# One group of lag instead of two for the convolution in the projection phase

### What is the reference?

```python
# x: 2 x 4096 x 512; the phase in question makes x1, x_conv and v
xn = _layernorm(x, axis=-1)
...
x1 = xn @ w1_w.T + w1_b
x_conv = _silu(_depthwise_conv(x1, conv_w))   # 3 taps along the sequence, per channel
x_ssm = _ssm(x_conv, A, B_ssm, C_ssm, D_ssm)  # h = h * sigmoid(A) + x * B; y = C.h + D * x
v = _silu(xn @ v1_w.T + v1_b)
return x_ssm * v @ w2_w.T + w2_b
```

### Which lines change?

Unit g-1 is now made in group g, and the last group makes both unit 14 and unit 15. Within a group, ScalarE makes a unit's middle part m-1 behind the eviction of x1's part m, and the last middle behind the fourth eviction. VectorE makes the left and the right term of one channel part directly after one another, instead of four left terms and then four right terms. In the last group the SiLU of parts 2 and 3 of both units stands ahead of nothing but v's fourth part, and the stores of z and v are interleaved. Since group 1 now has a unit, its side terms stand ahead of `state_rates` in VectorE's order.

```diff
+    def units_in(g):
+        return [c for c in ((g - 1, g) if g == NG - 1 else (g - 1,)) if c >= 0]
+
+    units = [(c, kt) for g in range(NG) for kt in range(KT) for c in units_in(g)]
...
-            if g >= 2:
-                store_z(g - 2)
+            if g == NG - 1:
+                for parts_v, parts_z in (((0,), (0,)), ((1,), (1,)), ((2,), (2, 3)), ((3,), ())):
+                    store_v(g, parts_v)
+                    for c in units_in(g):
+                        store_z(c, parts_z)
+                continue
+            if g >= 1:
+                store_z(g - 1)
             store_v(g)
...
-        store_z(NG - 2)
-        store_z(NG - 1)
...
-        def left_terms(c):
-        def right_terms(c):
+        def side_terms(c, kt):
             b, q = unit_of(c)
+            z, before, behind = zt[c % 2], col["conv"][:, kt, 0:1], col["conv"][:, kt, 2:3]
+            n = units.index((c, kt)) + 1
+            dve.wait_ge(mid_done, n)
+            if q < NGB:
+                nc.vector.scalar_tensor_tensor(z[:, kt, ::-1, :], x1_pair(b, q - 1, kt), before, z[:, kt, ::-1, :],
+                                               ALU.mult, ALU.add).then_inc(left_done, 1)
+                dve.wait_ge(left_done, n)
+                nc.vector.scalar_tensor_tensor(z[:, kt, ::-1, :], x1_pair(b, q, kt), behind, z[:, kt, ::-1, :],
+                                               ALU.mult, ALU.add).then_inc(right_done, 1)
+                return
...
                 normalise(g + 1)
             if g == 0:
                 weight_low(1, v1, v1_raw)
-            if g >= 2:
-                left_terms(g - 2)
-                right_terms(g - 2)
+            for kt in range(KT):
+                for c in units_in(g):
+                    side_terms(c, kt)
             if g == 1:
                 state_rates()
...
-        for c in (NG - 2, NG - 1):
-            left_terms(c)
-            right_terms(c)
...
+            act.wait_ge(x1_done, KT * min(c + 1, NG - 1) + kt + 1)
...
-                if g >= 2:
-                    if m == 0:
-                        act.wait_ge(x1_done, KT * g)
-                    middle(g - 2, m)
+                if m:
+                    for c in units_in(g):
+                        middle(c, m - 1)
+            for c in units_in(g):
+                middle(c, KT - 1)
...
-                if g >= 2:
-                    silu_z(g - 2, m)
+                for kt in ((0,), (1,), (2, 3), ())[m] if g == NG - 1 else (m,):
+                    for c in units_in(g):
+                        silu_z(c, kt)
...
-        act.wait_ge(x1_done, KT * NG)
-        for c in (NG - 2, NG - 1):
-            for kt in range(KT):
-                middle(c, kt)
-        for c in (NG - 2, NG - 1):
-            for kt in range(KT):
-                silu_z(c, kt)
```

More of the change, by code:

```diff
@@ L177, in load_x, with store_z, store_v @@
                 sp.dma_start(xg[h][:, 2 * u:2 * u + 2, :], rows[:, u, 2 * q:2 * q + 2, :]).then_inc(x_in[h], 16)
-        def store_z(c):
+        def store_z(c, parts=range(KT)):
             b, q = unit_of(c)
             lo, step = z_rows(c)
-            for kt in range(KT):
-                sp.wait_ge(z_done, KT * c + kt + 1)
+            for kt in parts:
+                sp.wait_ge(z_done, units.index((c, kt)) + 1)
                 sp.dma_start(scr["z"][kt * P:(kt + 1) * P, lo:lo + step + 1:step, b * NCB:(b + 1) * NCB],
                              zt[c % 2][:, kt, :, :]).then_inc(z_stored[c % 2], 16)
-        def store_v(g):
+        def store_v(g, parts=range(KT)):
             b, q = g // NGB, g % NGB
-            for kt in range(KT):
+            for kt in parts:
                 sp.wait_ge(v_done, KT * g + kt + 1)
@@ new lines, in side_terms @@
+            nc.vector.scalar_tensor_tensor(z[:, kt, 0, :], x1_row(b, 14, kt), before, z[:, kt, 0, :],
+                                           ALU.mult, ALU.add)
+            nc.vector.scalar_tensor_tensor(z[:, kt, 1, 1:], x1_row(b, 15, kt)[:, 0:NCB - 1], before,
+                                           z[:, kt, 1, 1:], ALU.mult, ALU.add).then_inc(left_done, 1)
+            dve.wait_ge(left_done, n)
+            nc.vector.scalar_tensor_tensor(z[:, kt, 0, 0:NCB - 1], x1_row(b, 0, kt)[:, 1:], behind,
+                                           z[:, kt, 0, 0:NCB - 1], ALU.mult, ALU.add)
@@ L314, in state_rates @@
+            nc.vector.scalar_tensor_tensor(z[:, kt, 1, :], x1_row(b, 1, kt), behind, z[:, kt, 1, :],
+                                           ALU.mult, ALU.add).then_inc(right_done, 1)
         def state_rates():
@@ L403, in silu_z @@
         def silu_z(c, kt):
-            act.wait_ge(right_done, KT * c + kt + 1)
+            act.wait_ge(right_done, units.index((c, kt)) + 1)
             flat = zt[c % 2][:, kt, :, :].rearrange("p r n -> p (r n)")
```

### Where does the old version spend its time?

How to read it: one execution, slowest core, us unless ns; L and a number is a source line. 1 busy time by engine, 2 the same in 40 slices (tenths; PEclk the granted TensorE clock), 3 DMA queues, 4 the chain that set the end, 5 groups by cost and what they waited for, 6 DMA issues and landing times. The chain is left out here.

```text
span 2239.7 us, 27576 instructions
## 1 busy us (share of the span) xinstructions
PE 2123.4 (95%) x9466; PEld 1670.9 (75%) x9466; DVE 1504.5 (67%) x2983; ACT 1016.9 (45%) x1705; POOL 820.3 (37%) x838
## 2 busy tenths in 40 slices
PE   7999999599869999999999999599999999999997
PEld 5888888234358888887888888478888888888886
DVE  5666554588676666666666665277777777777775
ACT  3445555300035545545454554264555444555442
POOL 0021000244345445445444544034443444443443
PEclk9999999799979999999999999799999999999999
DMA  3235333688822222222232231312222212221210
GB/s 144 99 122 166 118 131 109 244 273 295 265 87 81 95 87 83 95 87 83 76 132 86 85 95 57 121 58 84 87 93 68 66 66 84 87 94 67 66 39 38
DMA packets 165462, 241.40 MB, mean 108 GB/s; under 512 B 19273, under 2 KB 93257, under 8 KB 164170
## 3 DMA queue, kind: packets, MB, share of 16 engines
q1 hardware_dynamic: 162760, 231.31, 31.1%
q10 hardware_dynamic: 2562, 8.32, 1.0%
HBM read 138.86 MB, written 100.73 MB: 107 GB/s over the span
## 5 line engine op out<-in xcount | busy, mean ns | idle before, releaser
L95 PE MATMUL bank<-e_ring,e_w_hi 128*128 128x512 f32 x512 | 206.9, 404 | 19.2 <-DVE e_ring L1424 16.7
L97 PE MATMUL bank<-e_ring,e_w_lo 128*128 128x512 f32 x512 | 202.6, 396 | 0.0
L96 PE MATMUL bank<-e_ring,e_w_hi 128*128 128x512 f32 x512 | 202.6, 396 | 0.0
L1109 PE MATMUL bank<-d_kh,d_nat 128*128 128x512 f32 x768 | 194.5, 402 | 5.5 <-DVE d_kh L1008 5.5
L1424 DVE TENSOR_TENSOR e_ring<-e_mixed,e_ring 128x512 fp32r<-128x512 f32 x128 | 96.2, 751 | 125.5 <-ACT e_ring L1322 125.5
L1353 ACT ACTIVATE e_kr<-bank 128x512 f32<-128x512 f32 x64 | 38.0, 593 | 291.1 <-PE bank L97 235.6
L1109 PEld LDWEIGHTS bank<-d_kh,d_nat 128*128 128x128 f32 x768 | 140.5, 190 | 34.5 <-issue 6.6
L1299 POOL TENSOR_TENSOR e_x<-e_x,e_beta 128x512 f32<-128x512 f32 x64 | 83.0, 1297 | 224.7 <-ACT e_y L1344 224.7
L858 POOL TENSOR_TENSOR rstd<-d_var_eps,neg_half 128x1 f32<-128x1 f32 x64 | 35.1, 549 | 340.5 <-DVE d_var_eps L1028 340.5
L1305 POOL TENSOR_TENSOR e_x<-e_x,e_ff 128x512 f32<-128x512 f32 x64 | 82.5, 1289 | 210.5 <-DVE e_ff L1473 210.5
L221 POOL TENSOR_TENSOR b_rstd<-b_var_eps,neg_half 128x4 f32<-128x4 f32 x16 | 16.2, 1010 | 324.1 <-DVE b_var_eps L262 324.1
(11 more groups left out here) (208 smaller groups left out, 6345.4 us busy)
## 6 DMA issues: line engine op xcount, KB each, us to landing
b_xg<-in_L_attn_x SPq DMA_DIRECT2D x32, 512.0 KB, 4.9
scr_v<-b_vt SPq DMA_DIRECT2D x64, 256.0 KB, 3.0
scr_z<-b_zt SPq DMA_DIRECT2D x64, 256.0 KB, 2.1
c_z<-scr_z SPq DMA_DIRECT2D x64, 256.0 KB, 3.0
c_v<-scr_v SPq DMA_DIRECT2D x64, 256.0 KB, 3.1
scr_u<-c_v SPq DMA_DIRECT2D x64, 256.0 KB, 2.3
d_x<-in_L_attn_x SPq DMA_DIRECT2D x64, 256.0 KB, 4.0
d_ut_raw<-scr_u SPq DMA_DIRECT2D x32, 512.0 KB, 4.2
```

The costliest lines, as they stand in the source:

```text
L95: eng.matmul(out, lhs[hi], rhs[hi], start=first, stop=False, skip_group_check=onto)
L96: eng.matmul(out, lhs[hi], rhs[lo], start=False, stop=False, skip_group_check=onto)
L97: return eng.matmul(out, lhs[lo], rhs[hi], start=False, stop=last, skip_group_check=onto)
L1109: mm = pe.matmul(BG[c][:, :], s[:, i, cols], r[:, j, :], start=M % NTB == 0 and i == j, stop=M % NTB == NTB - 1 and i == 1, skip_group_che ...
```

### How long did it take before?

| what | us |
|---|---|
| time, median of 3 (2238.67 to 2241.35) | 2240.96 |
| profiled execution, its time | 2241.38 |
| profiled execution, its span | 2239.7 |
| TensorE busy, whole span | 2123.4 |
| last matmul of the projections starts | 400.67 |
| first instruction of the scan phase | 418.06 |
| TensorE busy in 130 to 380 us | 250.00 of 250.00 |
| fourth `low_part` (L273), for group 1 and for group 2, starts | 45.17, 68.83 |
| `state_rates` in group 1 starts (L316); its large reciprocal (L318) lasts | 51.88; 6.55 |
| one side term of 128x512 (L289, L305), mean | 0.75 |
| store of a v part, of a z part: issue to landing, median | 3.0, 2.1 |

### Faster or slower?

About level: a run takes 0.27% less time than it did.

| kernel | median, us | executions | lowest to highest |
|---|---|---|---|
| before | 2240.26 | 13 | 2237.59 to 2242.67 |
| changed | 2234.52 | 13 | 2230.43 to 2236.65 |

The ratio is 0.9973, with a 95% interval of 0.9966 to 0.9981: the change takes 5.7 us off, some 0.27%. The forecast was 9.5 us, with a range of 2227 to 2236 for the time.

The account below looks back on a forecast made before the run. TensorE, always busy in the projections from group 3 on, was taken as the bound, so time could move only at the phase's two ends: 2240.96 - 12.6 + 3.3 - 1.2 + 1.0 = 2231.4 us, range 2227 to 2236.

Parts of the forecast that it names:

- The tail: Phase end: the last two units' work runs under the last group's matmuls, scan begins near 405.4, gain 12.6 us.
- The stall in group 1: Group 1: `state_rates` behind unit 0's side terms puts the first low part at 67.2, so TensorE stalls 3.3 us.
- The limit for the first low part: Group 1: latest start of the first low part without a TensorE stall, 63.85 us, taken from 87.5 in group 2.
- the start of the fourth channel part's left term: Group 1, VectorE: 57.8 us, from 80.62 in group 2, one group of 23.66 earlier and one middle (0.8) later.
- The clock: Group 1: a stall this long may also let TensorE's clock fall; 1 us was put on that.
- Group 2: TensorE gets its 1.24 us wait back, because VectorE's side terms end about 1.4 us sooner; counted as -1.2 us.
- Steady state: Projections from group 3 on: TensorE always busy, same matmuls, evictions and terms in every group, so no change in time.
- The way to slower: Group 1's stall halves the clock for much of a group, breaks following groups, costs some 17 us; slower: chance 0.03.

### Why was the prediction right in its main steps and too hopeful by 4 us?

**The main cause of the outcome.** The change takes the last two convolution units out of the tail, where TensorE stood idle, and gains 12.4 us there. It gives more than half of that back in group 1, because the one-group lag puts the side terms of the first convolution unit (unit 0) ahead of `state_rates`, 7.9 us of table work in VectorE's order. The low parts, with which VectorE frees the banks that TensorE transposes the next input into, come behind both. TensorE waits 3.98 us, and in that wait its granted clock falls from 1.00 to 0.50. With `state_rates` moved to group 0 in the changed kernel and nothing else altered, the median went from 2234.52 to 2227.51 us, 13.1 under the kernel before (2240.60 in that session). With `state_rates` held back in the kernel before to about where the changed kernel has it, the time rose by 6.2 us, to 2246.79.

**The tail, forecast at -12.6 us.** Right. From the start of v's last eviction to the scan phase it took 16.96 us before and 4.52 after: -12.44. The work fits under the last group's matmuls: VectorE's last side term ends at 405.66 us, and the last matmul starts at 407.50. Two small misses cancelled by luck. The forecast had the four SiLUs delay v's last eviction by 0.4 us, and it wasn't delayed: it starts 0.42 us behind the last matmul's start in the changed kernel, 0.43 before. And from that eviction to the scan phase the forecast had 3.9 us, where 4.52 were measured.

**The stall in group 1, forecast at +3.3 us.** Right in place, 0.7 too small: 3.98 us of idle. The limit for the first low part, forecast at 63.85 us from group 2's wait of 1.24 us, held: 68.60 - 3.98 is 64.62, and 63.82 without a shift of 0.8 us that the whole changed execution has by the start of group 1. But the first low part started at 68.60, where 67.2 was forecast. Of the 1.4 us, 0.8 is that shift, and 0.6 is that the side terms ended later than forecast. The step that failed is the start of the fourth channel part's left term. The forecast let it start with its middle term. That one came when forecast: it ended at 58.55, or 57.75 without the shift, against 57.8. But VectorE was still busy with the two terms of the third part, begun at 57.79, and took up the fourth only at 59.24.

**The clock, forecast at +1.0 us.** This term missed most: 1 us was put on a fall of the clock that "may" come, and it came and cost 2.6 us in the profiled execution. From one group to the next it took 6.59 us longer, of which 3.98 were idle; half of the 5.1 us of work at half clock makes 2.55 of the rest, by estimate. The granted clock was 0.50 from about 67.6 to 74.4 us. The forecast priced the risk and not the event: it had read that the clock stays full for 2.7 us of idleness, and had a stall longer than that. The 2.7 us come from the mean of 0.58 and take a clock of 0.50 behind them, which the windows of the kernel before show:

```profile
402.00:403.00 1.00, 0.00 (x0) 0.00 (x0) 0.06 (x1) 1.00 (x3) 0.00 (x0) 1.00 0.00 0
403.00:404.00 1.00, 0.00 (x0) 0.00 (x0) 1.00 (x2) 1.00 (x2) 0.00 (x0) 0.86 0.77 261
404.00:405.00 1.00, 0.00 (x0) 0.00 (x0) 1.00 (x3) 1.00 (x3) 0.00 (x0) 0.50 1.01 334
```

The last matmul ended at 401.06 (400.67 + 0.39), and the clock fell near 403.7. By that one reading half clock should have been the likely case. The price of it, by estimate, is half of the working time at half clock, which was 5.1 us in this execution, and the forecast had no number for that length. No run shows the forecast's 1 us: beyond the idle time the traces show 2.61 us in the changed kernel and 1.8 (5.7 - 3.94) in the kernel before with `state_rates` held back. A stall of 1.80 us, which the changed kernel had with `state_rates` ahead of the side terms, left the clock at 1.00, and that kernel took 2229.39 us: 2.18 us less idle, 5.1 us less time by the medians and 4.6 from group to group in the traces. In all, the clock fell to 0.50 in the kernels with stalls of 3.98 and 3.94 us, and stayed at 1.00 in group 1 and group 2 of those with 1.24 and 1.80. After the 3.98 the next matmuls were slow from the first (0.63 us and more); after the 3.94 (`state_rates` held back in the kernel before) they slowed, from 0.39 to 0.63 us, only 1.2 us in.

**Group 2, forecast at -1.2 us.** Half of it came. The wait of 1.24 us became one of 0.64, not zero, in the changed kernel, and in the one with `state_rates` in group 0 too. There VectorE's side terms ended about 0.6 us sooner, measured from the group's start, where 1.4 was forecast. It is the same step as in group 1: the fourth middle term ended at 88.43 us, but VectorE, busy with the third part's two terms, took up the fourth part only at 89.30. A smaller part is the order of the terms: the right term waits for the left term of its channel part and starts 0.78 us behind it (59.24 and 60.02 in group 1), where the four right terms in a row of the kernel before (from 81.29 us, 2.74 in all) start 0.66 apart.

**Steady state, forecast at 0.** Right: TensorE is busy for 250.00 of the 250 us from 130 to 380, before and after. VectorE's paired side terms make it busy for 5 us longer in the whole span (1509.6 us against 1504.5), which costs nothing there, as it isn't the bottleneck.

**The way to slower.** The forecast's rival was that the stall's fall of the clock would last for much of a group and break the groups behind it, for 17 us. The clock did fall, but for under 7 us, 5 of them with work, and the groups behind were not disturbed. The stall and the clock cost 6.6 us in the trace. By the medians it is 7.0 us for moving `state_rates` out of the changed kernel's group 1, and 6.2 for holding it back in the kernel before.

**The sum.** Forecast: -12.6 + 3.3 - 1.2 + 1.0 = -9.5. By the two traces: -12.44 + 3.98 - 0.6 + 2.61, which is -6.45, and +1.2 that lies outside the terms (0.8 at the start, 0.4 behind the phase), which makes the 5.2 us between these two executions. The four terms together missed by 3.05 us. By the medians the change is worth -5.7 (the interval of the ratio gives -4.3 to -7.6), so the forecast missed by 3.8; what is left, under 1 us, is less than the width of that interval.

### What carries over to other kernels?

When a change pulls work one step forward, go through the first steps too, where one-off work (tables, constants) sits in the same engine's order: it isn't hidden by the average of the steady state. Price a stall of TensorE as its idle time and, where the clock falls, the work lost at the lower clock as well. Here the clock stayed at 1.00 with a stall of 1.80 us and fell to 0.50 with 3.98 and 3.94; with these two, 4 us of idle cost 6.6 and 5.7 us in the traces, 7.0 and 6.2 by the medians. And when a term waits for another engine, ask as well whether its own engine is free by then. If the one-off work has an earlier stretch in which its engine waits anyway, put it there: one moved call more than doubled the gain of this change.

### What did the runs show of the hardware?

The clock's moves weren't tied rigidly to the stall in these runs. With nearly the same idle time, it fell from 1.00 to 0.50 about 1.7 us before TensorE went on (changed kernel, 3.98 us) and 1.2 us after (the kernel before with `state_rates` held back, 3.94 us), and the stretch of work at half clock was 5.1 and some 3.4 us.

Matmuls of differing speed are also seen at the start of the program, where both kernels run the same instructions at nearly the same times. TensorE's timeline before:

```profile
20.79 0.63 PE L97 MATMUL bank<-b_xt,b_w 128*128 128x512 f32 x1
...
21.55 0.40 PE L96 MATMUL bank<-b_xt,b_w 128*128 128x512 f32 x1
```

And in the changed kernel:

```profile
22.44 0.63 PE L95 MATMUL bank<-b_xt,b_w 128*128 128x512 f32 x1
22.86 0.58 PE L96 MATMUL bank<-b_xt,b_w 128*128 128x512 f32 x1
23.28 0.39 PE L97 MATMUL bank<-b_xt,b_w 128*128 128x512 f32 x1
```

Its window there (us, then PE, PEld, DVE, ACT and POOL busy, granted clock, DMA share, GB/s):

```profile
21.00:23.00 2.00, 2.00 (x6) 1.52 (x6) 2.00 (x4) 2.00 (x5) 0.00 (x0) 1.00 0.93 260
```

The first matmul at full speed starts at 21.55 us in one and at 23.28 in the other, and this puts group 1 of the changed kernel 0.8 us later. The matmuls before it take 0.63 us, as at half clock behind the stall, but the granted clock reads 1.00 here in both executions (in 19:22 in the one before). So what made those long wasn't shown. The two executions have 4 and 8 slow matmuls of 128x512. The 13 executions of the changed kernel spread over 6.2 us, with mean granted clocks of 0.980 to 0.983 in the four fastest and 0.978 to 0.980 in the four slowest; whether falls of the clock of differing length make part of the spread wasn't shown either.
